# Rounding in the conversion to int32 and a five-step order for spiking attention, and a depthwise tap moved from VectorE to ScalarE

## The edit

Layer 2: the first of DVE's five taps is computed by ACT (`act_first_tap`), right after it has written the padded input of the pair.

Layer 3, rounding: ACT writes its relu as int32, and so rounds in the conversion, and DVE takes the minimum with 4 in one pass that writes bf16. Before, DVE took the minimum and added a large constant in one pass and subtracted it in a second. This applies to the input (one place per pair), to q, k, v (three) and to the attention (one).

Layer 3, order: one step i does the attention of pair i, the projection and output of pair i-1, the transposes and k times v of pair i+1, the q, k, v of pair i+2 and the normalization of pair i+3. The three groups of q, k, v matmuls stand between the other stages. The loop is written out, with steps from -3 to 8. q, k, v have PSUM banks 2 to 4 (0 to 2 before), the transposes bank 5, k times v bank 6, the attention bank 0 and the projection bank 1. The normalized and the rounded input have two buffers instead of one. The second half of the group norm stands after step -2 instead of after pair 0.

Layer 3, output: POOL adds the bias to x ahead of time, and DVE multiplies the projection's bank by the scale and adds that, in one pass. Before, ACT applied scale and bias and POOL added x. The low part of k times v is written in bf16 by the subtraction itself.

```diff
+        def act_first_tap(act, j, par):
+            act.wait_ge(l2_norm, j * 2 + 2)
+            wait(act, l2_pw, j - 1)
+            nc.scalar.activation(conv[par][:, :, :], tap_of(par, 0), ACT.Copy, scale=dw_u[:, 0:1]).then_inc(l2_first, 1)
         def dve_depthwise(dve, j, par):
-            dve.wait_ge(l2_norm, j * 2 + 2)
-            wait(dve, l2_pw, j - 1)
+            dve.wait_ge(l2_first, j + 1)
             y = conv[par][:, :, :]
-            for t in range(DVE_TAPS):
-                if t == 0:
-                    ins = nc.vector.tensor_scalar(y, tap_of(par, t), dw_u[:, 0:1], None, ALU.mult)
-                else:
-                    dve.wait_ge(l2_tap, j * DVE_TAPS + t)
-                    ins = nc.vector.scalar_tensor_tensor(y, tap_of(par, t), dw_u[:, t:t + 1], y, ALU.mult, ALU.add)
-                ins.then_inc(l2_tap, 1)
+            for i in range(DVE_TAPS):
+                if i:
+                    dve.wait_ge(l2_tap, j * DVE_TAPS + i)
+                nc.vector.scalar_tensor_tensor(y, tap_of(par, 1 + i), dw_u[:, 1 + i:2 + i], y,
+                                               ALU.mult, ALU.add).then_inc(l2_tap, 1)
...
+        ps_attn3, ps_proj3, ps_qkv3, ps_turn3, ps_kv3 = bank[0], bank[1], bank[2:5], bank[5], bank[6]
...
         def dve_l3_spike(dve, j, par):
             dve.wait_ge(l3["norm"], j * 2 + 2)
-            nc.vector.tensor_scalar(rounded[:, :], xn3[:, :], 4.0, ROUND, ALU.min, ALU.add).then_inc(l3["spike_a0"], 1)
-            dve.wait_ge(l3["spike_a0"], j + 1)
-            wait(dve, l3["qkv"], j * 3)
-            nc.vector.tensor_scalar(spike_in[0:C, :], rounded[:, :], ROUND, None, ALU.subtract).then_inc(l3["spike"], 1)
+            wait(dve, l3["qkv"], j * 3 - 3)
+            nc.vector.tensor_scalar(spike_in[par][0:C, :], xn3[par][:, :], 4, None, ALU.min).then_inc(l3["spike"], 1)
...
+        def act_l3_count(act, j, par, i0, i1):
+            for i in range(i0, i1):
                 act.wait_ge(l3["qkv"], j * 3 + (i + 1))
...
+                nc.scalar.activation(count3[par][:, i, :], ps_qkv3[i][0:C, :], ACT.Relu, bias=bn_b[:, i:i + 1],
+                                     scale=bn_s4[:, i:i + 1]).then_inc(l3["count"], 1)
+        def dve_l3_clip(dve, j, par, i0, i1):
+            for i in range(i0, i1):
+                dve.wait_ge(l3["count"], j * 3 + (i + 1))
                 if i == 0:
                     wait(dve, l3["attn"], j - 1)
-                nc.vector.tensor_scalar(qkv3[par][:, i, :], relu3[par][:, i, :], ROUND, None, ALU.subtract).then_inc(l3["round"], 1)
+                nc.vector.tensor_scalar(qkv3[par][:, i, :], count3[par][:, i, :], 4, None, ALU.min).then_inc(l3["clipped"], 1)
...
+        def pool_l3_bias(pool, j, par):
+            wait(pool, stored[par], j // 2 * 16)
+            if j < 2:
+                pool.wait_ge(l2_res, PAIRS)
+            pool.wait_ge(l3["norm"], 1)
+            nc.gpsimd.tensor_scalar(y_out[par][:, :], x_pair(j), bn_b[:, 3:4], None, ALU.add).then_inc(l3["x_bias"], 1)
+        def dve_l3_out(dve, j, par):
+            dve.wait_ge(l3["proj"], j + 1)
+            dve.wait_ge(l3["x_bias"], j + 1)
+            nc.vector.scalar_tensor_tensor(y_out[par][:, :], ps_proj3[0:C, :], bn_s4[:, 3:4], y_out[par][:, :],
+                                           ALU.mult, ALU.add).then_inc(l3["out"], 1)
...
+        L3_FIRST, L3_NORM, L3_LAST = -3, -2, PAIRS + 1
+        def pe_l3(pe):
+            for i in range(L3_FIRST, L3_LAST):
+                for at in pair3(i):
+                    pe_l3_attn(pe, *at)
+                for at in pair3(i - 1):
+                    pe_l3_proj(pe, *at)
+                for at in pair3(i + 2):
+                    pe_l3_qkv(pe, *at, 0, 1)
+                for at in pair3(i + 1):
+                    pe_l3_turn(pe, *at)
+                for at in pair3(i + 2):
+                    pe_l3_qkv(pe, *at, 1, 2)
+                for at in pair3(i + 1):
+                    pe_l3_kv(pe, *at)
+                for at in pair3(i + 2):
+                    pe_l3_qkv(pe, *at, 2, 3)
+                if i == L3_NORM:
+                    pe_group_norm(pe, 3, 1)
+        def act_l3(act):
+            for i in range(L3_FIRST, L3_LAST):
+                for at in pair3(i):
+                    act_l3_attn(act, *at)
+                for at in pair3(i + 2):
+                    act_l3_count(act, *at, 0, 1)
+                for at in pair3(i + 1):
+                    act_l3_turn(act, *at)
+                for at in pair3(i + 2):
+                    act_l3_count(act, *at, 1, 3)
+                for at in pair3(i + 3):
+                    if at[0] * 2 >= HB:
+                        gn_ready(act, 3, 1)
+                    act_l3_norm(act, *at)
+        def dve_l3(dve):
+            for i in range(L3_FIRST, L3_LAST):
+                for at in pair3(i + 2):
+                    dve_l3_spike(dve, *at)
+                for at in pair3(i):
+                    dve_l3_attn(dve, *at)
+                for at in pair3(i - 1):
+                    dve_l3_out(dve, *at)
+                for at in pair3(i + 2):
+                    dve_l3_clip(dve, *at, 0, 1)
+                for at in pair3(i + 1):
+                    dve_l3_kv(dve, *at)
+                for at in pair3(i + 2):
+                    dve_l3_clip(dve, *at, 1, 3)
+                if i == L3_NORM:
+                    dve_group_norm(dve, 3, 1)
```

More of the change, by code:

```diff
@@ L250, in build @@
         conv = [sb(f"conv{i}", [C, 2 * SIDE, SIDE]) for i in range(2)]
-        xn3 = sb("xn3", [C, 2 * T])
-        spike_in = sb("spike_in", [128, 2 * T], BF16)
-        relu3 = [sb(f"relu3_{i}", [C, 3, 2 * T]) for i in range(2)]
+        xn3 = [sb(f"xn3_{i}", [C, 2 * T], I32) for i in range(2)]
+        spike_in = [sb(f"spike_in{i}", [128, 2 * T], BF16) for i in range(2)]
+        count3 = [sb(f"count3_{i}", [C, 3, 2 * T], I32) for i in range(2)]
         qkv3 = [sb(f"qkv3_{i}", [C, 3, 2 * T], BF16) for i in range(2)]
-        relu_a = sb("relu_a", [C, 2 * T])
-        rounded_a = sb("rounded_a", [C, 2 * T])
-        rounded = sb("rounded", [C, 2 * T])
+        count_a = sb("count_a", [C, 2 * T], I32)
         kvT = sb("kvT", [128, 2, 4, C], BF16)
         kv = sb("kv", [C, 2, C])
-        kv_lo = sb("kv_lo", [C, 2, C])
         kv_parts = sb("kv_parts", [C, 2, 2, C], BF16)
         spike_a = sb("spike_a", [128, 2 * T], BF16)
-        y3 = sb("y3", [C, 2 * T])
         y_out = [sb(f"y_out{i}", [C, 2 * T]) for i in range(2)]
@@ L401, in build @@
                         *(t[:, :, :, :] for t in v0), *(t[:, :, :, :] for t in v1), w1[C:, :],
-                        w3_parts[C:, :, :], spike_in[C:, :], spike_a[C:, :],
+                        w3_parts[C:, :, :], *(t[C:, :] for t in spike_in), spike_a[C:, :],
                         *(t[:, :, :, :] for t in pad)]
@@ L1177, in pair_loop_rest @@
             body(eng, PAIRS - 1, 1, False, False)
-        def nothing(eng):
-            pass
         def x_pair(j):
             return x[:, bass.ds(j * N2, N2)]
-        l2_norm, l2_tap, l2_pw, l2_y, l2_res = (sem("l2_" + n) for n in ("norm", "tap", "pw", "y", "res"))
+        l2_norm, l2_first, l2_tap, l2_pw, l2_y, l2_res = (sem("l2_" + n) for n in ("norm", "first", "tap", "pw", "y", "res"))
         def act_pad(act, j, par):
@@ L1221, in pe_pointwise @@
             for t in range(PE_TAPS):
-                nc.tensor.matmul(o, tapT[:, t, :], tap_of(par, DVE_TAPS + t), start=(t == 0), stop=False)
+                nc.tensor.matmul(o, tapT[:, t, :], tap_of(par, SUM_TAPS + t), start=(t == 0), stop=False)
             pe.wait_ge(l2_tap, j * DVE_TAPS + DVE_TAPS)
@@ L1261, in pe_l2 @@
                 pe_pointwise(pe, j + 1, 1 - par)
-        l3 = {n: sem("l3_" + n) for n in ("norm", "spike_a0", "spike", "qkv", "relu", "round_a", "round",
-                                          "turned", "turned_sb", "kv", "kv_step", "attn", "relu_a", "round_b",
-                                          "spike_a", "proj", "y", "out")}
+        l3 = {n: sem("l3_" + n) for n in ("norm", "spike", "qkv", "count", "clipped", "turned", "turned_sb", "kv", "kv_step",
+                                          "attn", "count_a", "spike_a", "proj", "x_bias", "out")}
         stored = [sem(f"l3_stored{i}") for i in range(2)]
         ATTN_SCALE = float(np.float32(12 ** -0.5 * 2)) / 64
+        ps_attn3, ps_proj3, ps_qkv3, ps_turn3, ps_kv3 = bank[0], bank[1], bank[2:5], bank[5], bank[6]
         def act_l3_norm(act, j, par):
-            wait(act, l3["spike_a0"], j * 1)
+            wait(act, l3["spike"], j - 1)
             for k in range(2):
@@ L1275, in act_l3_norm @@
                 act.wait_ge(gn_done, 2 * gn_count(3, 0))
-                nc.scalar.activation(xn3[:, k * T:(k + 1) * T], x_of(s), ACT.Relu, bias=gn_shift[:, bass.ds(s, 1)],
-                                     scale=gn_rstd[:, bass.ds(s, 1)]).then_inc(l3["norm"], 1)
+                nc.scalar.activation(xn3[par][:, k * T:(k + 1) * T], x_of(s), ACT.Relu, bias=gn_shift[:, s:s + 1],
```

(77 more changed lines are left out.)

70 lines of the change are left out of this document (11 added, 59 removed).

## What the kernel has to compute

```python
def quant(x): return jnp.round(jnp.clip(x, 0.0, 4.0))
def spike(x): return quant(x) / 4.0
def conv_bn(x, w, gamma, beta, mean, var):
    y = jnp.einsum('oc,bchw->bohw', w, x)
    s = gamma / jnp.sqrt(var + BN_EPS)
    return y * s[None, :, None, None] + (beta - mean * s)[None, :, None, None]
# layer 2
y = depthwise_3x3(x, u_dw) / s_dw        # padding 1, weights -1, 0, 1
y = pointwise(y, u_pw) / s_pw
# layer 3, 8 heads of 12 channels
xs = spike(x)
q = spike(conv_bn(xs, q_w, ...)); k = spike(conv_bn(xs, k_w, ...)); v = spike(conv_bn(xs, v_w, ...))
kv = jnp.einsum('bhnd,bhne->bhde', k, v)
attn = jnp.einsum('bhnd,bhde->bhne', q, kv) * (12 ** -0.5 * 2)
out = conv_bn(spike(attn), p_w, ...)
```

## Baseline

| | us |
|---|---|
| time, median of 3 runs | 474.39 |
| lowest, highest | 474.2, 477.4 |
| profiled execution: its own time | 480.05 |
| profiled execution: its span | 478.3 |

### Its profile

One profiled execution on the slowest core, in us unless ns is written; L12 is line 12 of the kernel. 1 busy time (PEld: TensorE's weight loads), 2 busy tenths in 40 slices (PEclk: granted clock), 3 DMA queues, 4 the chain that ended last, 5 costly groups with the idle time before them and its releaser, 6 DMA issues.

```text
span 478.3 us, 14126 instructions
## 1 busy us (share of the span) xinstructions
PE 399.5 (84%) x4971; PEld 290.6 (61%) x4971; DVE 336.7 (70%) x786; ACT 246.6 (52%) x554; POOL 195.4 (41%) x326
## 2 busy tenths in 40 slices
PE   0257889999998978899999999999979895758673
PEld 0257578888887856678787787877753221334341
DVE  0588388777877727767777677777827997576782
ACT  0010567877787354566566655666343321465772
POOL 8011166667566714443434344443531534012212
PEclk9999999999999889999999999999998999576985
DMA  8700000000000000000000000000000000000101
GB/s 283 137 5 0 1 3 3 1 0 0 0 0 0 1 2 1 1 3 1 0 0 0 0 0 0 0 0 0 2 3 0 0 0 1 0 16 17 30 21 49
DMA packets 8510, 7.01 MB, mean 15 GB/s; under 512 B 5058, under 2 KB 8130, under 8 KB 8354
## 3 DMA queue, kind: packets, MB, share of 16 engines
q1 hardware_dynamic: 3984, 5.26, 3.6%
q10 hardware_dynamic: 4498, 1.38, 1.7%
HBM read 5.06 MB, written 1.57 MB: 14 GB/s over the span
## 4 chain that ended last, share of the span: by engine, by line
PE 68%; DVE 13%; issue 7%; ACT 6%; DMA 3%; POOL 1%; DVEq 1%; ACTq 1%; POOLq 0%
PE bank L752 11%; PE bank L779 11%; PE bank L720 11%; PE bank L761 9%; PE bank L730 6%; PE bank L1294 5%; PE bank L822 4%; DVE conv L1213 3%; PE bank L809 3%; DMA table<-in_L_conv_rpb_table 3%; PE bank L1222 2%; PE bank L561 2%; PE bank L824 1%; DVE stats L590 1%; ACT kvT L1329 1%
## 5 line engine op out<-in xcount | busy, mean ns | idle before, releaser
L978 POOL TENSOR_TENSOR probs<-probs,row_max 128x384 f32<-128x384 f32 x128 | 105.2, 828 | 125.5 <-DVE row_max L942 124.4
L938 DVE TENSOR_TENSOR probs<-bank,bias 128x384 f32<-128x384 f32 x128 | 65.4, 553 | 58.3 <-PE bank L752 58.0
L843 ACT ACTIVATE probsT<-bank 128x384 f32<-128x384 f32 x128 | 60.9, 492 | 66.7 <-PE bank L761 66.7
L942 DVE TENSOR_REDUCE row_max<-probs 128x6 f32<-128x384 f32 x128 | 68.2, 545 | 0.9
L761 PE MATMUL bank<-cst,probs 128*128 128x128 f32 x384 | 63.0, 282 | 0.0
L752 PE MATMUL bank<-k,q 64*64 64x128 f32 x1536 | 58.4, 284 | 3.9 <-ACT k L888 2.2
L779 PE MATMUL bank<-v,probsT 128*64 128x18 f32 (+1 forms) x1536 | 57.9, 220 | 1.7 <-ACT probsT L843 0.9
L779 PEld LDWEIGHTS bank<-v,probsT 128*64 128x64 f32 x1536 | 50.3, 138 | 13.3 <-issue 11.2
L752 PEld LDWEIGHTS bank<-k,q 64*64 64x64 f32 x1536 | 42.7, 136 | 24.6 <-issue 24.5
L904 DVE COPY v<-bank 64x384 f32<-64x384 f32 (+1 forms) x96 | 46.7, 487 | 11.9 <-PE bank L730 9.7
L761 PEld LDWEIGHTS bank<-cst,probs 128*128 128x128 f32 x384 | 44.7, 142 | 10.3 <-issue 4.4
(11 more groups left out here) (143 smaller groups left out, 622.3 us busy)
## 6 DMA issues: line engine op xcount, KB each, us to landing
rel_bc<-in_L_conv_rel_index SPq DMA_DIRECT2D x1, 2048.0 KB, 9.3
x<-in_x SPq DMA_DIRECT2D x4, 384.0 KB, 12.3
out_dram<-y_out SPq DMA_DIRECT2D x8, 192.0 KB, 2.1
w<-in_L_conv_w_qkv ACTq DMA_DIRECT2D x1, 432.0 KB, 5.0
cst<-in_consts ACTq DMA_DIRECT2D x1, 421.0 KB
p<-in_L_conv_w_out ACTq DMA_DIRECT2D x1, 144.0 KB, 4.9
pos<-in_L_conv_pos_emb SPq DMA_DIRECT2D x8, 2.0 KB
b_qk<-in_L_conv_qkv_b ACTq DMA_DIRECT2D x8, 0.1 KB, 6.9
```

Of the source, the lines that this page charges most:

```text
L843: nc.scalar.activation(probsT[w][:, :], ps_probsT[w % 2][:, 0:NP * 128], ACT.Exp).then_inc(L.s.probsT_sb, 1)
L938: nc.vector.tensor_tensor(out, scores, b, ALU.add).then_inc(L.s.biased, 1)
L942: nc.vector.tensor_reduce(row_max[w][:, :], probs[w][:, :, :], AX.X, ALU.max).then_inc(L.s.maxed, 1)
L978: nc.gpsimd.tensor_tensor(probs[w][:, :, :], probs[w][:, :, :], by_row(row_max[w]), ALU.subtract).then_inc(L.s.shifted, 1)
```

## Forecast, written ahead of the run

DVE was taken to bound layer 2 and a serial hand-over between engines layer 3. Gains of 3 (layer 2), 12 (six steps) and 0.5 us (start), with filling -1 and drain +1, made 15.5 us: 459 us, range 451 to 467.

## Timing with the edit

Faster: a run takes 2.8% less time than it did.

| | before | after |
|---|---|---|
| median, us | 475.25 (474.2 to 477.4, 4 runs) | 463.52 (462.29 to 464.35, 4 runs) |
| ratio, 95% interval | | 0.9718, 0.9679 to 0.9757 |
| profiled execution: its own time, its span | 480.05, 478.3 | 464.35, 462.5 |
| mean granted clock of TensorE in it | 0.945 | 0.973 |

The change gains 2.8% by the ratio. The ratio stands for a kernel before of 477.0 us (463.52 / 0.9718), so it is a gain of about 13.4 us; the two medians of the table lie only 11.7 us apart. In the 29 executions that stand beside the first experiments the kernel before had a median of 476.82 us (474.0 to 480.0), so the four in the table lie low in its spread. The two traces lie 15.8 us apart. Cut at the same places they differ as follows (start to start, us; layer 2 from ACT's first padded input to the last pair's pointwise product).

A forecast was written before the change was run, and what follows sets the result against it.

The forecast's parts named there:

- six steps: Layer 3, transposes of pair 1 to those of pair 7: 34 us against 46, a gain of 12 us.
- The tap: Layer 2: moving DVE's 0.47 us first tap to ACT makes TensorE bind; 0.45 us a pair, 3 us over seven.
- The step: One later layer 3 step: about 5.5 us of TensorE work, taken as 5.7 us with small waits.
- The serial hand-over is what binds, and the change cuts it twice: Layer 3's later steps of about 7 us: no engine full; each rounding loses a 0.42 us DVE pass, and stages interleave.
- the start: Start of layer 3: loses a pass, a gain of 0.5 us.
- the filling: Layer 3 ahead of its six steps: gets the group norm, a loss of 1 us.
- the end: Layer 3's drain: loses a DVE pass and has its residual on DVE, a gain of 1 us.
- The total: Whole kernel: 3 + 12 + 0.5 = 15.5 us of gain, so 459 us.
- The rival of a low clock all through layer 3: Layer 3 steps about 8.9 us, six 53 us, kernel near 480 us; called unlikely, slower by over 1% given 0.02.

## Looking back

### Why the prediction was right on the total, and where its reasons failed

**Main cause.** Layer 3's six steps between the transposes of pair 1 and of pair 7 took 34.4 us in place of 45.7 (44.0 in a trace with only the tap moved, so 1.7 us of the difference is not the change's). That needed two edits together. The single rounding pass in the old order gained 0.8% (ratio 0.9918) and left the step at 6.2 to 6.4 us at the full clock, where it had been 6.4 to 6.6; the new order with the old rounding, the tap moved and the output on DVE took 473.7 us against 473.6 us with the tap moved and layer 3 left alone, so it gained nothing measurable. The old step at the full clock was ACT's passes back to back (relu of the attention, copy of the transposes, three relus of q, k, v, scale and bias of the projection, normalize), 4.9 us, and one wait of 1.47 us for the matmuls; rounding on DVE was not on that way, so taking rounding passes off DVE alone shortened the step by 0.1 to 0.3 us only. The new order gives ACT other work while it waits: with the output put back on ACT it had 5.0 us of work and 0.7 us of waits, and the step was 5.74 us. But with the old rounding the new order fills DVE, with 6.4 us of work in a step of 7.2. With order and rounding, DVE has 4.2 us and the step is 5.73. Against the kernel before, the tap alone gave 0.9942, the rounding alone 0.9918, and order, output and tap together 0.9923. If the two effects were independent, all together would give 0.984 (0.9918 times 0.9923); measured was 0.9718 (0.9679 to 0.9757).

**How much of it is the clock.** Part. In the old order, matmuls on constants in TensorE's waits, which compute nothing, kept the granted clock at 1.00 and gained 0.75% (0.9925, 0.9888 to 0.9961). In the new kernel the clock of the last five of the six steps was 1.00 without them. At the full clock on both sides a step fell from 6.4 to 6.6 us to 5.73, by 0.65 to 0.9 us, or 4 to 5 us over six steps; the rest of the 11.3 us in the traces is the clock and the group norm that left this stretch, and how it divides between them was not measured. What in TensorE's activity makes the clock fall in one step of the old order and not in the next was not settled: with the old rounding in the new order TensorE waited up to 1.92 us at a time in steps at 1.00, and with the single rounding in the old order it waited 1.91 to 1.95 us once a step, in steps at 0.77 and 0.78 as well as at 1.00.

**The tap: 3 us forecast, 2.8 us measured (1.1 to 4.3 by the interval), with a step that did not come as told.** DVE set layer 2's pace, and losing its 0.47 us pass brought a pair from 5.07 to 4.63 us, as forecast. It did not do so in all seven distances between products: of two traces whose first matmuls ran alike, the one with the tap moved is 0.4 to 0.7 us shorter in five of them and 0.02 and 0.16 us in the two beside the group norm, and its first product starts 0.2 us later. That makes 2.5 us of layer 2, and 2.0 us between two traces with slow first matmuls. The forecast had TensorE bind after the change. It is full then, but so is DVE, and the product starts 0.06 us after DVE's last tap.

**The step: 5.7 us forecast, 5.73 measured, for a wrong reason.** The prediction took TensorE's load as 5.5 us a step and added small waits. That load, 0.785 of a step of 7 us, came from a window at a clock of 0.85. At 1.00, where the new kernel runs, it is 4.15 us, and 1.6 us of the step are waits. TensorE does not bind; a chain does: ACT normalizes, DVE clips, the first three matmuls, ACT counts (relu to int32), ACT copies the transposes, k times v, the last three matmuls, ACT counts, and again. Another chain is as long within 0.1 us: from the copy and k times v on through DVE's split of the product, its two clips and the clip of the next pair's input. Leaving out POOL's pass shortened only the second and left the step at 5.73 us; moving the normalize off the first gave 5.08 us in the one step without a pass of POOL and 5.67 in the later ones. The right number came from an overpriced engine and an underpriced wait.

**"The serial hand-over is what binds, and the change cuts it twice".** The prediction put the two rounding passes on the way that closes the old step, and treated the missing passes and the interleaving as two cuts that add. The passes were not on it: without them the step at the full clock was 0.1 to 0.3 us shorter, for 2 us less work on DVE. They count in the new order, where DVE would be full with them. Alone neither cut does much for a step at the full clock, 6.4 to 6.6 us before (6.2 to 6.4 us with the rounding, 6.9 and 7.2 us with the order); what the rounding gained alone it gained for the most part in the start, the filling and the end.

**The filling, from layer 3's first matmul to the transposes of pair 1: 1 us of loss forecast, 2.1 us in the traces.** Against the trace with only the tap moved it is 3.1 us (15.8 against 12.7). The group norm moved into it, which the forecast had, and it ran at a clock of 0.50 up to the transposes of pair 0 and of 0.75 up to those of pair 1; the old filling was at 0.50 and 0.56 in one trace and at 0.70 and 0.76 in the other. With the new order and the old rounding it was 16.8 us.

**The end, from pair 7's transposes on, and the start, from layer 2's last product to layer 3's first matmul: 1 and 0.5 us of gain forecast, 1.3 and 0.45 in the traces.** With the output back on ACT and POOL the stretch to the end was 12.7 us, as before the change.

**The total: 15.5 us forecast, 13.4 by the ratio, 15.8 between the traces.** The forecast time was 474.39 - 15.5 = 458.9 us, and 463.5 was measured. Of these 4.6 us, 2.6 are the base: the forecast started from 474.39 us, and the ratio stands for 477.0. The other 2 are the gain: the filling missed by 1.1 to 2.1 us, and the six steps gained 9.6 to 11.3 us in place of 12. That 15.8 us between the traces looks like the forecast is chance. The trace of before is of an execution of 480.05 us, 3.1 over 477.0, and its granted clock was low, 0.945 on average: among that kernel's 29 executions beside the experiments those with 0.945 took 479.2 to 480.0 us, and the one with 0.97 took 474.0. It is 1.9 us longer ahead of layer 2, where nothing changed, and its first eight matmuls of layer 2 took 5.37 us, where the next eight took 3.60. A difference between two traces holds such accidents of the clock beside what the change saves.

**The rival of a low clock all through layer 3** did not come: the clock was 0.50 in most of the filling, for 3 us in the first of the six steps and from 454.5 us on, at the end, and 1.00 from the transposes of pair 2 to those of pair 7. The rival was also priced too high: 8.9 us of TensorE work a step, where the 4.15 us at the full clock would make about 8.3 us at half of it, an estimate.

### What to carry to other kernels

Read an engine's load in the clock that it will have after the change: busy us from a stretch at 0.85 overstate it, and make a chain of hand-overs look like a full engine. When an interleaving is meant to shorten a chain, check that the engine that serves most hand-overs has room for it; here the order was worth nothing before DVE had lost 2 us of a 7 us step. Before a pass is counted as saved, look whether the engine that closes the period waits for it: here ACT did not wait for DVE's rounding. And when two chains have nearly one length, taking a cost off one shows nothing; look for a single period in the trace where the other one is missing. Last, two traces of one kernel can lie several us apart by the clock alone, so subtract stretches of traces only where the clock was alike.

### What the runs showed of the hardware

- The conversion to int32 costs ACT next to nothing: 776 ns for 96 x 512 into int32 and 772 into f32. DVE's pass on it took 0.42 us where POOL was idle, as on f32 (422 ns):

```profile
L1298 ACT ACTIVATE count<-bank,bn_b,bn_s 96x512 int32<-96x512 f32 x24 | 18.6, 776 | 17.9 <-PE bank L1289 17.9
L1307 DVE TENSOR_SCALAR qkv<-count 96x512 bf16<-96x512 int32 x24 | 12.2, 525 | 11.6 <-ACT count L1298 11.6
```

- The mean of 525 ns in the second group comes from POOL: while its pass of 1.76 us ran, two of DVE's clips took 1.15 us together, and 0.86 in the kernel without that pass; the subtraction of k times v's parts took 0.64 to 0.81 us and 0.35. POOL's own pass took 1.69 to 1.77 us there and 1.56 in the last pair, where DVE was idle beside it. The Trainium skill, page "SBUF — State Buffer", section "SBUF: two separate sides", has VectorE and GpSimd share a port pair that whoever starts first holds for a whole instruction, where the VectorE operation uses both ports or has two SBUF inputs and GpSimd reads SBUF. The trace agrees that the subtraction, which has two inputs in SBUF, gets longer beside POOL's pass over x (0.65 us against 0.35). It does not agree on the whole instruction: POOL's pass ran from 431.74 to 433.50 us, and the subtraction started behind it at 432.06 and ended at 432.70, 0.8 us before it. And in two variants a subtraction that began within 0.05 us of POOL's pass took only 0.35 and 0.38 us. That the clips use both ports no row here shows. The output's pass, 741 to 747 ns in all eight, never grew, but POOL was idle then.
- TensorE's granted clock rose when its waits were filled with matmuls on constants: the six steps of the old order ran at 0.81, 0.56, 0.80, 1.00, 0.77 and 1.00, and with the waits filled at 1.00 in five of them and 0.58 in the one where a wait was left unfilled. The kernel got 0.75% faster by it.
- The same matmuls can run at either clock from one execution to the next. The first eight of layer 2, each time behind the same wait of 1.56 us, took 5.37 us in four of nine traces and 3.67 us in the other five, whatever the kernel.
